# Value products of two attention steps issued together, with padded transposes of the negated maxima ahead of them

## The chip, the cores and the metric

The kernel runs on one core of a Trainium2 chip. The metric is device time in microseconds of one execution, the median of several runs.

## The reference

A language-model tower of depth one, on 2048 token ids. Each id is looked up in a token table and in a joined table of categories, and the two halves of 128 make a row h of 256 channels. Then

```python
h = h + attn(layernorm(h))      # 16 heads of 64, RMS-normed q and k
h = h + ffn(layernorm(h))       # three cycles of a coupling network on all rows
# attn, for head h, query i, key j <= i:
gate   = softplus(k . u_n / 8)
scores = q . k / 8 - (i - j) * softplus(omega[h]) * slope[h] * gate[j]
y      = softmax(scores) @ v
```

Inputs and output are float32. Only the attention stage is touched by the change.

## The kernel before

The program is written by hand for five engines, each with its own instruction list and semaphores between them. It has three stages: lookup, layer norm and the projections to queries, keys and values (TensorE, lines 931 to 999); attention; output projection and coupling network.

**Attention.** The heads are taken in eight pairs. A pair has 2048 queries in four blocks of 512, and a block b has 4(b+1) key tiles of 128; `STEPS` lists the 40 combinations (block, key tile) of a pair, so that a step is one key tile against one query block for both heads. The last four steps of a block lie on the diagonal: their scores are 512, 384, 256 and 128 columns wide. `bodies` runs two pairs (80 steps) per turn of a hardware loop, so 320 steps in all. All engines walk the same steps k, each in the order that its own `steps` writes out.

**TensorE** (`steps`, line 1041) does for each step and each of the two heads: the score product, in two matmuls that accumulate into one bank (lines 1058 and 1061; on the diagonal a mask product, line 1060, between them), and then one "maximum unit" (`max_unit`, line 1004, matmul at 1009): raw scores of a query tile against up to 512 keys, for a later block, whose only use is the row maximum. 80 maximum units per pair run 40 units ahead of the scores. Then come the value products of step k-2 (`pv`, line 1014, matmul at 1026): 64 rows of output for each head, one head in the upper and one in the lower half of the bank's partitions, float32, so that each uses half of the array's columns. Last comes what `misc_at(iv, k)` lists for the step. Of kind "sums" (`misc`, matmul at line 1038, at steps 7, 15, 27 and, for the block before, 3) are two products of ones with the accumulated probabilities, again of 64 rows each. Of kind "row" (step after 4, 20 and 32) is the transpose of the negated maxima (`transpose_rows`, line 1011, instruction at 1012): `nm`, 128 x 8 or 128 x 16 float16, is transposed to 8 or 16 rows of the bank MISC.

**ScalarE** (`steps`, line 793) turns each score unit into probabilities (line 808: exponential, from one of three score banks, `S_RING`, into one of ten slots of PB, `P_RING`). For "sums" it makes 1/sum by a logarithm (788) and an exponential (791), for "row" it copies the transposed rows out (774), and SyncE sends them by DMA to row 127 of B1, where the score products of the next block read them.

**VectorE** (`steps`, line 1393) reads the maximum units out of their two banks (`MX_RING`; `max_read`, line 1360: 1371 for plain units, 1368 with mask on the diagonal). At steps 4, 20 and 32 it negates the maxima of one or two blocks (`negate`, line 1373: reductions at 1377, scaling to float16 at 1380, the latter signalling `nm_ready`). Then it adds the first head's probabilities of step k-1 to `acc` (`add_up`, line 395: L412, or L409 for the first tile of a block), and scales a finished block's output (`output`, 1391).

**GpSimd** (`steps`, line 648) adds the second head's probabilities, step by step, with the same `add_up`. `add_up` waits for `exp_done`.

What sets the order around the change is only this handwritten order and these waits: maximum unit m waits for the read of m-2 (`mx_read`), a score unit for the exponential of three units before (`exp_done`), value products for both exponentials of their step, an exponential for `pv_done` and `sums` of five steps before, a transpose for `misc_read` (the bank MISC is free) and `nm_ready`, a product of sums for both `sums` semaphores.

Of the kernel before, what the change touches and what calls it, by code (L numbers as in the profile page):

```python
# [20 lines left out]
P = 128  # L21
# [14 lines left out]
NC = 5  # L36
MAX_ROW = P - 1
S_RING, MX_RING, P_RING = 3, 2, 10
WST = 4


# [22 lines left out]
def tower(nc, x, tok_table, op_table, var_table, const_table, struct_table, special_table,  # L64
# [5 lines left out]
    with ctx:  # L70
        def sb(name, shape, dt, where=ctx):
            return where.enter_context(nc.sbuf_tensor(name, shape, dt))
# [94 lines left out]
        bts = sb("bts", [P, 2, 2, NSTEP], F32, att)  # L167
        mxp = sb("mxp", [P, 2, NB, 2 * TPB, NB], F32, att)
        nmf = sb("nmf", [P, 2, TPB, 2], F32, att)
        nm = sb("nm", [P, 2, 2, TPB], F16, att)  # L170
        carry = sb("carry", [P, NMAX], F32, att)
        mrow = sb("mrow", [2 * 2 * TPB, P], F16, att)
        ones = sb("ones", [P, D], F32, att)
# [51 lines left out]
        def bank(n):  # L225
            return PS[:, n, :]
# [122 lines left out]
        def misc_at(iv, k):  # L349

            out = []
            for i, (at, kind, par, what) in enumerate(MISC_USES):
                before_all = isinstance(iv, int) and iv == 0 and par < 0
                no_next = isinstance(iv, int) and iv == LAST and kind == "row" and what == (0, 1) and par == 1
                if at == k and not before_all and not no_next:
                    out.append((i, kind, par, what))
            return out
# [37 lines left out]
        def add_up(e, eng, iv, k, hd):  # L395

            par, s_ = divmod(k, NSTEP)
            b, j = STEPS[s_]
            c0 = P * max(j - TPB * b, 0)
            done = iv * PER_BODY + k  # L400
            src = PB[:, (2 * k + hd) % P_RING, c0:]
            dst = acc[:, b % 2, hd, c0:]
            e.wait_ge(exp_done, done * 2 + hd + 1)
            if j == 0:

                if not (isinstance(iv, int) and iv == 0 and par == 0 and b < 2):
                    e.wait_ge(misc_done, sums_done(iv, par, b - 2) if b >= 2 else sums_done(iv, par - 1, b + 2))

                eng.tensor_tensor(dst, src, ones[:, 0:1].broadcast_to([P, BLK]), ALU.mult).then_inc(sums[hd], 1)  # L409
            else:  # L410
                e.wait_ge(sums[hd], done)
                eng.tensor_tensor(dst, dst, src, ALU.add).then_inc(sums[hd], 1)  # L412
# [503 lines left out]
        def _(e):  # L916
# [91 lines left out]
                q0 = BLK * b + P * qt  # L1008
                pe.matmul(dst, BM[:, hd, q0:q0 + P], A1[:, r, hd, BLK * c:BLK * c + n], start=True, stop=True).then_inc(mx_done, 1)  # L1009

            def transpose_rows(n):
                return pe.transpose(bank(MISC)[0:n, 0:P // 2].bitcast(F16), nm[:, 0:n // (2 * TPB), :, :].rearrange("p b h t -> p (b h t)"), ident16[:, :])

            def pv(iv, k):
                par, s_ = divmod(k, NSTEP)
                b, j = STEPS[s_]
                c0 = P * max(j - TPB * b, 0)
                q = iv * 2 + par
                if j == 0:
                    e.wait_ge(o_done, q * NB + (b + 1))  # L1020
                if j >= TPB * b and j % TPB == 0:
                    e.wait_ge(ld_v[b], q * 16 + 16)
                e.wait_ge(exp_done, iv * (2 * PER_BODY) + (2 * k + 2))
                for hd in range(2):
                    rows = slice(D * hd, D * (hd + 1))
                    last = pe.matmul(o_bank(b)[rows, c0:], V[:, j, rows], PB[:, (2 * k + hd) % P_RING, c0:],  # L1026
                                     start=j == 0, stop=j == block_tiles(b) - 1)
                last.then_inc(pv_done, 1)

            def misc(i, kind, iv, upar, what):  # L1030
                e.wait_ge(misc_read, iv * NMISC + (i + 1))
                if kind == "row":
                    e.wait_ge(nm_ready, iv * 6 + (3 * upar + {(2,): 2, (3,): 3, (0, 1): 4}[what]))
                    transpose_rows(2 * TPB * len(what)).then_inc(misc_done, 1)
                else:
                    for hd in range(2):
                        e.wait_ge(sums[hd], iv * PER_BODY + (NSTEP * upar + BLOCK_END[what]))
                        last = pe.matmul(bank(MISC)[D * hd:D * (hd + 1), :], ones[:, :], acc[:, what % 2, hd, :], start=True, stop=True)  # L1038
                    last.then_inc(misc_done, 1)

            def steps(iv, first, end):
                for k in range(first, end):
                    par, s_ = divmod(k, NSTEP)
                    b, j = STEPS[s_]
                    c0 = P * max(j - TPB * b, 0)
                    q = iv * 2 + par
                    if j == 0:
                        e.wait_ge(ld_b[b], q * 32 + 32)
                        e.wait_ge(mrow_in, q * 128 + {0: 64, 1: 64, 2: 96, 3: 128}[b])
                    if j >= TPB * b and j % TPB == 0:  # L1050
                        e.wait_ge(ld_a2[b], q * 16 + 16)
                    units = list(max_units(iv, k))
                    for hd in range(2):
                        unit = 2 * k + hd
                        at_least(e, exp_done, iv * (2 * PER_BODY) + (bank_before(unit) + 1))
                        dst = s_bank(unit)[:, c0:]
                        keys, queries = slice(P * j, P * (j + 1)), slice(BLK * b + c0, BLK * (b + 1))
                        pe.matmul(dst, A1[:, par, hd, keys], B1[:, hd, queries], start=True, stop=False)  # L1058
                        if j >= TPB * b:
                            pe.matmul(dst[:, 0:P], identb[:, :], mask_s[:, :], start=False, stop=False)  # L1060
                        pe.matmul(dst, A2[:, hd, keys], B2[:, hd, queries], start=False, stop=True).then_inc(s_done, 1)  # L1061
                        if hd < len(units):
                            at, mpar, m = units[hd]
                            if m == 0:
                                e.wait_ge(ld_a1[mpar], iv * 32 + 32 * (2 if par else 1))
                            if m in BLOCK_STARTS:
                                e.wait_ge(ld_bm[MAXES[m][0]], iv * 32 + 16 * (at // NMAX) + 16)
                            e.wait_ge(mx_read, iv * (2 * NMAX) + (at - 1))
                            max_unit(m, mpar)
                    if not (isinstance(iv, int) and iv == 0 and k < 2):  # L1070
                        pv(iv, k - 2)
                    for i, kind, upar, what in misc_at(iv, k):
                        misc(i, kind, iv, upar, what)

            e.wait_ge(consts, NCONST)
            e.wait_ge(ct_copied, 2)
# [4 lines left out]
                at_least(e, mx_read, m - 1)  # L1081
                max_unit(m, 0)
            e.wait_ge(nm_ready, 1)
            transpose_rows(2 * 2 * TPB).then_inc(misc_done, 2)
            bodies(e, steps)
            pv(LAST, PER_BODY - 2)
            pv(LAST, PER_BODY - 1)
# [109 lines left out]
        def _(e):  # L1197
# [157 lines left out]
            e.wait_ge(k_stored, 16 * (NT // 2))  # L1355
            e.wait_ge(v_stored[1], 16 * (NT // 2))
            e.wait_ge(c_stored, 16)
            v.memset(ones[:, :], 1.0).then_inc(o_done, 2)

            def max_read(m, r, count):  # L1360
# [32 lines left out]
            def steps(iv, first, end):  # L1393
                for k in range(first, end):
                    par, s_ = divmod(k, NSTEP)
                    units = list(max_units(iv, k))
                    for at, mpar, m in units:
                        max_read(m, mpar, iv * (2 * NMAX) + (at + 1))
                    last_pair = isinstance(iv, int) and iv == LAST and par == 1
                    if s_ in T_AT and not (last_pair and T_AT[s_] == (0, 1)):  # L1400
                        blocks = T_AT[s_]
                        reads = NMAX * par + LEAD + 2 * s_ + 2
                        if last_pair:
                            reads = min(reads, 2 * NMAX)
                        r = 1 - par if blocks == (0, 1) else par
                        rows = [i for i, use in enumerate(MISC_USES) if use[1] == "row" and use[0] <= k]
                        e.wait_ge(misc_done, iv * NMISC + (rows[-1] + 2 if rows else 1))
                        negate(r, blocks, iv * (2 * NMAX) + reads, iv * 8 + (dv0 + 2 + 4 * par + {4: 1, 20: 2, 32: 4}[s_]))
                    if not (isinstance(iv, int) and iv == 0 and k == 0):
                        add_up(e, v, iv, k - 1, 0)  # L1410
                    if k > 0:
                        for i, kind, upar, what in misc_at(iv, k - 1):
                            if kind == "sums":
                                output(iv, upar, what)

            bodies(e, steps)
            add_up(e, v, LAST, PER_BODY - 1, 0)
            output(LAST, 1, NB - 1)

            fd = Chain(ff_dve)  # L1420
# [123 lines left out]
```

## Time and profile before

| | us |
|---|---|
| median of three runs (lowest, highest) | 1173.09 (1172.34, 1174.35) |
| span of the profiled execution | 1172.2 |
| attention loop within it, about | 285 to 1015 |
| TensorE matmul busy | 1062.2 (91%) |
| VectorE busy | 941.9 (80%) |
| ScalarE busy | 662.1 (56%) |
| GpSimd busy | 599.2 (51%) |

The profile shows the span of the profiled execution; no separate device time stands beside it, and the span lies 0.9 us under the median. The mean granted TensorE clock of the whole span is 0.954 of full speed. Busy shares are averages over the three stages. In the chain of waits each stretch of the span belongs to the instruction that everything after it was waiting for. In a timeline each row gives start, duration, engine, line, operation and count; matmuls are pipelined, so that their durations overlap and their pace is read from start to start.

### The profile page before, as it was taken

How to read it: one execution, taken by the hardware profiler on the slowest of the kernel's cores; microseconds unless marked ns; L12 is line 12 of the kernel's file. 1: busy time of each engine (PE TensorE's matmuls, PEld its weight loads, DVE VectorE, ACT ScalarE, POOL GpSimd, SP SyncE). 2: the span in 40 equal slices, each digit the busy share in tenths (PEclk: the TensorE clock that was granted, in tenths of full speed). 3: DMA queues.
4: the chain of work that ended last, by engine and by line, in shares of the span. 5: the costliest groups of instructions: out<-in, count | busy, mean ns of one | idle time of the engine just before them, and what ended most of it. 6: DMA issues, size and time to landing. Idle time of an engine off the chain costs nothing.

```text
span 1172.2 us, 21634 instructions
## 1 busy us (share of the span) xinstructions
PE 1062.2 (91%) x5528; PEld 506.9 (43%) x5528; DVE 941.9 (80%) x2052; ACT 662.1 (56%) x1122; POOL 599.2 (51%) x480
## 2 busy tenths in 40 slices
PE   2599999825999999899999899999999999898997
PEld 1477777611333333233333333333333333397664
DVE  4789898756878988687988777988998997386798
ACT  3366666610555665456556456566566566555884
POOL 3789996500465455355455345545545545410354
PEclk9889999955999999999999999999999999999997
DMA  4134345363201301401401400220230110000002
GB/s 142 63 118 139 116 148 168 132 165 81 61 20 54 91 22 39 98 15 47 106 15 37 112 20 24 79 63 19 72 76 19 56 31 1 21 2 1 1 1 72
DMA packets 91590, 74.56 MB, mean 64 GB/s; under 512 B 9266, under 2 KB 86840, under 8 KB 91480
## 3 DMA queue, kind: packets, MB, share of 16 engines
q1 hardware_dynamic: 89944, 71.16, 21.3%
q0 software_dynamic: 1536, 2.11, 0.7%
q8 instruction: 47, 0.77, 0.3%
q14 instruction: 63, 0.52, 0.2%
HBM read 46.64 MB, written 27.61 MB: 63 GB/s over the span
## 4 chain that ended last, share of the span: by engine, by line
PE 75%; DVE 6%; issue 6%; DMA 4%; POOL 3%; ACT 3%; SPq 1%; DVEq 1%; ACTq 0%; POOLq 0%
PE PS L1026 24%; PE PS L1058 13%; PE PS L1009 10%; PE PS L1061 10%; PE PS L1105 4%; PE PS L931 4%; PE PS L1133 3%; PE PS L1038 2%; DMA qT_d<-STQ 2%; DMA E<-L_tok_special_table_dram,spec_ids 1%; PE PS L1144 1%; PE PS L1060 1%; DVE mxp L1371 1%; PE PS L939 1%; POOL KW L632 1%
## 5 line engine op out<-in xcount | busy, mean ns | idle before, releaser
L808 ACT ACTIVATE PB<-PS,bts 128x512 f32<-128x512 f32 (+3 forms) x640 | 383.1, 621 | 255.3 <-PE PS L1061 220.1
L412 POOL TENSOR_TENSOR acc<-acc,PB 128x512 f32<-128x512 f32 (+3 forms) x288 | 343.9, 1194 | 270.1 <-ACT PB L808 269.5
L1371 DVE TENSOR_REDUCE mxp<-PS 128x1 f32<-128x512 f32 x384 | 257.9, 686 | 93.8 <-PE PS L1009 92.5
L1026 PE MATMUL PS<-PB,V 128*64 128x512 f32 (+3 forms) x1280 | 304.5, 555 | 0.0
L1009 PE MATMUL PS<-A,BM 128*128 128x512 f16 (+3 forms) x640 | 229.4, 362 | 21.5 <-DMA BM<-qT_d 11.1
L1058 PE MATMUL PS<-B,A 128*128 128x512 f16 (+3 forms) x640 | 227.6, 356 | 12.8 <-issue 8.1
L412 DVE TENSOR_TENSOR acc<-acc,PB 128x512 f32<-128x512 f32 (+3 forms) x288 | 220.2, 765 | 16.7 <-ACT PB L808 15.6
L1061 PE MATMUL PS<-B,A 128*128 128x512 f16 (+3 forms) x640 | 224.4, 351 | 0.0
L1058 PEld LDWEIGHTS PS<-B,A 128*128 128x128 f16 x640 | 62.3, 97 | 248.0 <-ACT PB L808 165.0
L1368 DVE CUSTOM_DVE_ANT_0 PS<-PS,mask_m 128x128 f32<-128x128 f32 (+3 forms) x256 | 125.3, 495 | 21.3 <-issue 20.8
L1026 PEld LDWEIGHTS PS<-PB,V 128*64 128x64 f32 x1280 | 63.7, 135 | 108.5 <-issue 93.8
L1009 PEld LDWEIGHTS PS<-A,BM 128*128 128x128 f16 x640 | 63.2, 99 | 85.4 <-DVE mxp L1371 21.1
L409 POOL TENSOR_TENSOR acc<-PB,ones 128x512 f32<-128x512 f32 x32 | 33.6, 1050 | 128.6 <-ACT PB L808 128.6
L931 PE MATMUL PS<-wh,XH 128*128 128x512 f32 x192 | 82.5, 430 | 4.6 <-DVE QN L1306 3.4
L1061 PEld LDWEIGHTS PS<-B,A 128*128 128x128 f16 x640 | 63.2, 99 | 34.7 <-issue 1.4
L931 PE MATMUL PS<-wl,XH 128*128 128x512 f32 x192 | 77.8, 405 | 0.0
L931 PE MATMUL PS<-wh,XL 128*128 128x512 f32 x192 | 77.7, 405 | 0.0
L1060 PE MATMUL PS<-mask_s,identb 128*128 128x128 bf16 x256 | 56.6, 222 | 0.0
L632 POOL TENSOR_TENSOR KW<-KN,wqk 128x1024 f32<-128x1024 f32 x16 | 41.6, 2602 | 22.5 <-DVE KN L1306 22.0
L672 POOL TENSOR_TENSOR TL<-TT,TH 128x512 fp32r<-128x512 f32 x13 | 20.8, 1602 | 62.6 <-ACT TH L853 62.6
L931 PEld LDWEIGHTS PS<-wh,XH 128*128 128x128 f32 x192 | 37.7, 196 | 13.2 <-issue 4.7
L931 PEld LDWEIGHTS PS<-wh,XL 128*128 128x128 f32 x192 | 37.3, 194 | 9.2
(199 smaller groups left out, 1421.0 us busy)
## 6 DMA issues: line engine op xcount, KB each, us to landing
v_d<-VS SPq DMA_DIRECT2D x16, 512.0 KB, 2.6
qT_d<-STQ SPq DMA_DIRECT2D x8, 1024.0 KB, 6.0
kT_d<-STK SPq DMA_DIRECT2D x8, 1024.0 KB, 6.3
B<-qT_d SPq DMA_DIRECT2D x32, 256.0 KB, 3.6
A<-kT_d SPq DMA_DIRECT2D x32, 256.0 KB, 2.8
V<-v_d SPq DMA_DIRECT2D x32, 256.0 KB, 3.2
A<-kT_d SPq DMA_DIRECT2D x8, 512.0 KB
BM<-qT_d SPq DMA_DIRECT2D x32, 128.0 KB, 5.3
```

The source lines that it names most:

```text
L412: eng.tensor_tensor(dst, dst, src, ALU.add).then_inc(sums[hd], 1)
L632: g.tensor_tensor(KW[:, :, :], KN[:, :, :], wqk[:, :].rearrange("p (o d) -> p o d", o=1).broadcast_to([P, H, D]), ALU.mult).then_inc(kw_re ...
L808: a.activation(PB[:, unit % P_RING, c0:], s_bank(unit)[:, c0:], ACT.Exp, bias=bts[:, par, hd, s_:s_ + 1], scale=0.125).then_inc(exp_done, 1)
L931: last = pe.matmul(dst[:, ck, :], xs[:, r, half, :], ws[:, half, m, 512 * ck:512 * (ck + 1)], start=k == 0, stop=k == 5)
L1009: pe.matmul(dst, BM[:, hd, q0:q0 + P], A1[:, r, hd, BLK * c:BLK * c + n], start=True, stop=True).then_inc(mx_done, 1)
L1026: last = pe.matmul(o_bank(b)[rows, c0:], V[:, j, rows], PB[:, (2 * k + hd) % P_RING, c0:], start=j == 0, stop=j == block_tiles(b) - 1)
L1058: pe.matmul(dst, A1[:, par, hd, keys], B1[:, hd, queries], start=True, stop=False)
L1060: pe.matmul(dst[:, 0:P], identb[:, :], mask_s[:, :], start=False, stop=False)
L1061: pe.matmul(dst, A2[:, hd, keys], B2[:, hd, queries], start=False, stop=True).then_inc(s_done, 1)
L1105: last = pe.matmul(bank(t % 2)[:, 0:C], xs[:, t % 2, pair, :], ws[:, pair, :], start=k == 0 and pair == 0, stop=k == 2 and pair == NP - 1)
L1368: v.tensor_tensor_reduce(out=src, in0=src, in1=mask_m[:, BLK - n:], scale=1.0, scalar=3 * NEG, op0=ALU.add, op1=ALU.max, accum_out=to).the ...
L1371: v.tensor_reduce(to, src, AX.X, ALU.max).then_inc(mx_read, 1)
```

## The change

`steps` of TensorE issues value products only at odd k, those of steps k-3 and k-2 one after the other. The uses of kind "row" are issued ahead of them, those of kind "sums" behind them, as before. `nm` grows from 128 x 2 x 8 to 128 x 16 x 8 elements; the added part is set to zero once, and each transpose takes all 128 columns, so that it writes 128 rows of MISC (ScalarE copies 8 or 16 of them, as before). VectorE adds up at odd k only, the steps k-1 and k, behind its reads of the maxima of step k.

```diff
+PV_GROUP = 2
...
-        nm = sb("nm", [P, 2, 2, TPB], F16, att)
+        nm = sb("nm", [P, P // (2 * TPB), 2, TPB], F16, att)
...
-            def transpose_rows(n):
-                return pe.transpose(bank(MISC)[0:n, 0:P // 2].bitcast(F16), nm[:, 0:n // (2 * TPB), :, :].rearrange("p b h t -> p (b h t)"), ident16[:, :])
+            def transpose_rows():
+                return pe.transpose(bank(MISC)[:, 0:P // 2].bitcast(F16), nm[:, :, :, :].rearrange("p b h t -> p (b h t)"), ident16[:, :])
...
-                    if not (isinstance(iv, int) and iv == 0 and k < 2):
-                        pv(iv, k - 2)
-                    for i, kind, upar, what in misc_at(iv, k):
-                        misc(i, kind, iv, upar, what)
+                    uses = misc_at(iv, k)
+                    for i, kind, upar, what in uses:
+                        if kind == "row":
+                            misc(i, kind, iv, upar, what)
+                    if k % PV_GROUP == PV_GROUP - 1:
+                        for before in range(PV_GROUP + 1, 1, -1):
+                            if not (isinstance(iv, int) and iv == 0 and k < before):
+                                pv(iv, k - before)
+                    for i, kind, upar, what in uses:
+                        if kind == "sums":
+                            misc(i, kind, iv, upar, what)
...
+            e.wait_ge(bt_ready, NB)
+            ch.wait(e)
+            v.memset(nm[:, 2:, :, :], 0.0)
             v.memset(ones[:, :], 1.0).then_inc(o_done, 2)
...
-                    if not (isinstance(iv, int) and iv == 0 and k == 0):
-                        add_up(e, v, iv, k - 1, 0)
+                    if k % PV_GROUP == PV_GROUP - 1:
+                        for at in range(k - PV_GROUP + 1, k + 1):
+                            add_up(e, v, iv, at, 0)
...
             bodies(e, steps)
-            add_up(e, v, LAST, PER_BODY - 1, 0)
             output(LAST, 1, NB - 1)
```

## Rows read from the trace of the kernel before

**Rows 1.** The page: span, and busy time by engine.
```profile
span 1172.2 us, 21634 instructions
PE 1062.2 (91%) x5528; PEld 506.9 (43%) x5528; DVE 941.9 (80%) x2052; ACT 662.1 (56%) x1122; POOL 599.2 (51%) x480
```

**Rows 2.** The page: the chain that ended last, shares by engine.
```profile
PE 75%; DVE 6%; issue 6%; DMA 4%; POOL 3%; ACT 3%; SPq 1%; DVEq 1%; ACTq 0%; POOLq 0%
```

**Rows 3.** Busy time by stretch of the attention loop, with granted clock.
```profile
core 0: us, PE busy (x) PEld busy (x) DVE busy (x) ACT busy (x) POOL busy (x), PEclk, DMA share, GB/s
474.00:566.00 92.00, 87.14 (x428) 29.25 (x426) 73.14 (x185) 50.95 (x87) 47.34 (x39) 0.98 0.20 51
566.00:658.00 92.00, 92.00 (x467) 31.75 (x466) 79.76 (x204) 54.55 (x96) 47.95 (x42) 1.00 0.21 56
```

**Rows 4.** Timeline of TensorE, one wide step: start, duration, engine, line.
```profile
607.65 0.39 PE L1058 MATMUL PS<-B,A 128*128 128x512 f16 x1
...
608.74 0.38 PE L1009 MATMUL PS<-A,BM 128*128 128x512 f16 x1
609.04 1.08 PE L1026 MATMUL PS<-PB,V 128*64 128x512 f32 x4
610.06 0.39 PE L1058 MATMUL PS<-B,A 128*128 128x512 f16 x1
```

**Rows 5.** Timeline of TensorE, value products with sums behind them.
```profile
600.95 1.08 PE L1026 MATMUL PS<-PB,V 128*64 128x512 f32 x4
601.86 1.03 PE L1038 MATMUL PS<-acc,ones 128*64 128x512 f32 x4
602.82 0.39 PE L1058 MATMUL PS<-B,A 128*128 128x512 f16 x1
```

**Rows 6.** Timeline, weight loads of a transpose and of the product after it.
```profile
527.19 0.08 PEld L1012 LDWEIGHTS PS<-ident,nm 128*8 128x8 f16 x1 [0.81 <-issue]
...
527.34 0.10 PEld L1058 LDWEIGHTS PS<-B,A 128*128 128x128 f16 x1
```

**Rows 7.** Timeline around the negation of step 32 and its transpose.
```profile
639.81 1.33 ACT L808 ACTIVATE PB<-PS,bts 128x512 f32<-128x512 f32 x2 [1.07 <-PE PS L1061]
639.86 1.34 DVE L1371 TENSOR_REDUCE mxp<-PS 128x1 f32<-128x512 f32 x2 [0.45 <-PE PS L1009]
...
640.10 0.38 PE L1009 MATMUL PS<-A,BM 128*128 128x512 f16 x1
...
641.31 1.26 POOL L412 TENSOR_TENSOR acc<-acc,PB 128x512 f32<-128x512 f32 x1 [0.78 <-ACT PB L808]
...
641.51 1.16 DVE L1380 TENSOR_SCALAR nm<-nmf 128x8 f16<-128x8 f32 x2
...
643.66 0.22 PE L1012 MATMUL PS<-ident,nm 128*16 128x128 f16 x1
```

**Rows 8.** Timeline around the negation of step 20.
```profile
523.94 0.22 PE L1009 MATMUL PS<-A,BM 128*128 128x128 f16 x1
...
524.81 0.17 DVE L1380 TENSOR_SCALAR nm<-nmf 128x8 f16<-128x8 f32 x1
```

**Rows 9.** Waits in the attention loop: engine, line, releaser, us, times, longest.
```profile
PEld PS L1009 <- DVE mxp L1371: 8.2, 24, 0.8
...
PEld PS L1009 <- DVE mxp L1368: 3.2, 4, 1.8
```

**Rows 10.** Timeline, adds of VectorE and GpSimd.
```profile
638.72 0.69 DVE L412 TENSOR_TENSOR acc<-acc,PB 128x512 f32<-128x512 f32 x1
...
643.65 1.27 POOL L412 TENSOR_TENSOR acc<-acc,PB 128x512 f32<-128x512 f32 x1 [1.08 <-ACT PB L808]
...
644.01 1.46 DVE L412 TENSOR_TENSOR acc<-acc,PB 128x512 f32<-128x512 f32 x1
```

**Rows 11.** Timeline of ScalarE behind a product of sums.
```profile
602.94 0.60 ACT L788 ACTIVATE lnr<-PS 128x512 f32<-128x512 f32 x1 [0.98 <-PE PS L1038]
...
603.65 0.63 ACT L791 ACTIVATE R<-lnr 128x512 f32<-128x512 f32 x1
```

More of the change, by code:

```diff
@@ L1033, in misc @@
                     e.wait_ge(nm_ready, iv * 6 + (3 * upar + {(2,): 2, (3,): 3, (0, 1): 4}[what]))
-                    transpose_rows(2 * TPB * len(what)).then_inc(misc_done, 1)
+                    transpose_rows().then_inc(misc_done, 1)
                 else:
@@ L1083, in _ @@
             e.wait_ge(nm_ready, 1)
-            transpose_rows(2 * 2 * TPB).then_inc(misc_done, 2)
+            transpose_rows().then_inc(misc_done, 2)
             bodies(e, steps)
```

## The prediction

> **What bounds the kernel now.** I read the page's first two parts, then its chain of waits, then busy time by stretch, then the timeline of single steps. The span is 1172.2 us and TensorE is busy for 91% of it [rows 1]. The chain that ended last lies on TensorE for 75% [rows 2]. In the attention loop (from about 285 to 1015 us, 320 steps) TensorE is busy for the whole of a 92 us stretch at the full 2.4 GHz (granted clock 1.00) and VectorE for 79.8 us of it; another stretch has a hole of 5 us, on which the change has no hold [rows 3]. So TensorE sets the pace and VectorE follows with 87%: anything taken from TensorE counts until VectorE, or its exchange with GpSimd, comes last.
>
> **One wide step.** It runs from 607.65 to 610.06, 2.41 us [rows 4]. Six full-array products go at 0.22 apart (1.09 from the first to the last); the last starts at 608.74 and would be through at 608.96, but the value products (which use the array in two column halves) start at 609.04, and the next full-array product 1.02 after them. At 600.95 value products are followed by the two half-array products of the sums: full-array work resumes at 602.82, 1.87 later [rows 5]. One block alone takes 1.02, so the second adds 0.85. This is what a block costs by itself; the other 0.17 of the 1.02, and 0.09 ahead of it, belong to the change of shape and not to the block: 0.26 a step.
>
> **The change part by part.**
> *Value products in twos.* TensorE now issues the scores and maxima of an even and an odd step (a burst, below), then the value products of steps k-3 and k-2. 320 trips into half-array work become 160; the sums, all on odd steps (3, 7, 15, 27 of 40), still ride behind value products. Saved: 160 x 0.26 = 41.6 us.
> *Transposes.* 24 run now between value products and the next full-array product: 527.19 to 527.34, 0.15 each, of which 0.055 is columns (128, where 512 take 0.22) [rows 6]. Padded to 128 x 128 and put into full-array work each should take some 0.06: 24 x 0.1 = 2.4 us saved. The load grows from 8 or 16 columns to 128: the rows price this at 0.08 against 0.10, hidden beside products either way. The Trainium skill, "TensorE: Matmul & The Clock Gate", section "LDWEIGHTS (loading the stationary operand)", says the load takes its columns over 1.2 GHz; by that padding adds 0.1 us each and the 2.4 us are gone. The rows show 0.02 more, so I keep them.
> *The transposes' cover.* Here time goes back. The negated maxima are made by VectorE at steps 4, 20 and 32 and transposed a step later. Now two blocks of value products lie between; afterwards none. At 640.10 TensorE starts step 32's last maximum; the negation (L1380) stands from 641.51 to 642.67 although its kind takes 0.17 alone, because GpSimd adds from 641.31 to 642.57; the transpose starts at 643.66 [rows 7]. Without the block between, step 33 (six products, one of 128 columns only) ends 0.22 + 1.15 later, near 641.5; VectorE's and GpSimd's times don't move, since scores and exponentials of step 32 lie where they lay. TensorE then waits from 641.5 until 642.7, 1.2 us. At step 20 the last maximum is through at 524.0, step 21 (scores of 384 columns) takes 4 x 0.16 + 2 x 0.11 + 2 x 0.055 = 0.97 and so ends at 525.0; the negation ends at 524.98 [rows 8]: a tie, unless GpSimd is adding. I give this and step 4 together 0.2. Eight times 1.2 + 0.2 = 11 us. Lower bound 0, if the negation comes ahead of GpSimd's add; upper 24 x 1.2 = 29 us.
> *Reads of the maxima.* Two banks hold them, so product m waits for the read of m-2. TensorE waits for such reads now for 8.2 + 3.2 = 11 us in 28 places [rows 9]. In the new order four maxima come within 2.6 us (they came at two per 2.41), then none for 1.96. VectorE's reads take 0.61 to 0.68 (two in 1.34 at 639.86 [rows 7]), so four end about 3.3 to 3.5 after the burst began, and then two adds follow (L412, both steps' at once; 0.6 apart). VectorE and GpSimd adds exclude one another: VectorE's of 638.72 took 0.69; that of 644.01, behind GpSimd's of 643.65 to 644.92, took 1.46 and ended 0.55 after it [rows 10]. GpSimd's last add is due behind the burst's fourth exponential, four of 0.63 to 0.67 [rows 7] after the first score (through at 0.6): 0.6 + 2.5 + 0.2 = 3.3 us. That is a dead heat. If VectorE wins, its adds end at 4.5, before the next burst needs it at 5.4 (burst period 4.56). If it loses: 3.3 + 1.27 + 1.2 = 5.8, the reads are 0.4 late and the third maximum product, due 1.73 after the burst's start (6.29), waits until 5.8 + 0.61 + 0.06 (my estimate for the signal) = 6.47, near 0.2. So a wide burst loses 0.1 on the mean. Of 20 bursts per pair of heads four or so are narrow (score blocks of 256 and 128 columns: less TensorE time, the same four reads); each I give 0.4 to 0.5. Eight pairs: 8 x (16 x 0.1 + 4 x 0.45) = 27 us, against some 8 there already in the same places: 19 more. Bounds: 0 more, and 0.27 for every one of 150 bursts with maxima, 40 us.
> *ScalarE.* Behind each of 32 sums it runs a logarithm and an exponential, 0.60 and 0.63 us [rows 11], ahead of the next burst's first exponentials; the third score of a burst reuses the first bank of three, and comes at 1.3 with no value products between. Estimate 32 x 0.16 = 5 us; from 0 to 10.
> *Waits further off.* The P ring is 10 units, five steps; value products now trail by up to three, adds by one more: free. VectorE's add of an odd step now waits for that step's own exponential, which queues the next burst's reads behind it; this is in the race above. SyncE: the rows go out earlier, loads wait for the same counts, slack of a step. GpSimd's order is unchanged. The new memset and its two waits run once before attention, while TensorE waits for loads: under 0.2 us, hidden.
>
> **Sum.** -41.6 - 2.4 + 11 + 19 + 5 = -9. The profiled execution spans 1172.2, 0.9 below the median of 1173.09, so I apply the difference to the median: 1164.
>
> **Rivals.**
> *A, some of it is given back* (forecast, 0.42): 1155 to 1170.
> *B, nearly all stays* (0.18). VectorE wins the race and the burst's reads keep up; only the negation waits are left: -44 + 11, with up to 12 more, 1140 to 1153. For: VectorE has 13% to spare [rows 3]. Against: the dead heat.
> *C, nothing moves* (0.13): what is saved and what is waited for cancel within 2.3 us; the bound of 0.2% is what a measurement here can tell. It holds also the case that the change does not do what it says, if each value block kept its own entry and exit; [rows 5] speak against it.
> *D, VectorE's chain becomes the period* (0.27), slower. Place: the burst's end. GpSimd comes first every time and a read takes 0.68: 5.8 + 1.36 + 0.06 = 7.2 for the fourth product, due 6.94; the wide burst then lasts 4.56 + 0.27 = 4.83, what two steps last now. Nothing is gained there, and the narrow bursts (8 x 4 x 0.45 = 14), the negation waits (11) and ScalarE (5) stand against what bursts without maxima and the transposes save (10 x 0.26 + 2.4 = 5) and some 10 in middling bursts: +15 at its full, 1176 to 1190. It decides from 44 us of new waits on. The Trainium skill, "SBUF — State Buffer", section "SBUF: two separate sides", says that the pair of ports which VectorE and GpSimd share is locked for a whole instruction and the loser fully blocks. By that rule an add placed behind four reads can lose a full 1.27 us; the trace agrees in this one case, 1.46 against 0.69.
>
> **Numbers.** The time is A's, 1164. The range reaches into B, down to 1147, and into D, up to 1184; it leaves out half of B and two fifths of D, 0.2. Faster 0.60 (A and B), within 0.2% 0.13, slower 0.27.
>
> **What would show it.** Right: value products eight to a group with 1.87 between their start and the next full-array product; wide bursts of 4.6 to 4.75; TensorE waiting for L1380 ahead of the transposes, about 1 us at step 33; more waiting of L1009 for VectorE's reads; VectorE adds of 1.2 us and more behind GpSimd's. Wrong: a spacing between value blocks over 0.85, which takes the gain at its source; no wait at step 33; waits of L1009 unchanged at 11 us (then B), or wide bursts at 4.8 (then D).

## The result and the profile after

1227.55 us median (1225.62 to 1229.35) against 1172.71 for the kernel before on the same chip: ratio 1.0468, 95% interval 1.0449 to 1.0486. The change makes the kernel 55 us slower; the forecast was 1164, in the range 1147 to 1184. Rival D had the sign, and between a quarter and a third of the size (15 us, at most 17).

The page of the changed kernel, the lines that answer to [rows 1] and [rows 2]. Its line numbers are one higher than before up to about 1060 and 11 higher in VectorE's `steps`: 1026 is now 1027, 1058 is 1059, 1061 is 1062, 1009 is 1010, 1012 is 1013, 412 is 413, 808 is 809, 1371 is 1382, 1368 is 1379, 1380 is 1391.

```profile
span 1225.9 us, 21635 instructions
PE 1051.4 (86%) x5528; PEld 532.9 (43%) x5528; DVE 1010.7 (82%) x2053; ACT 647.9 (53%) x1122; POOL 602.5 (49%) x480
...
PE 46%; DVE 22%; issue 18%; DMA 4%; ACT 4%; POOL 3%; DVEq 2%; SPq 1%; ACTq 0%; POOLq 0%
```

TensorE's part of the chain fell from 75% to 46%, VectorE's rose from 6% to 22%. VectorE is 69 us busier with the same work; one group of the page carries most of it (busy, mean ns of one, idle before):

```profile
L413 DVE TENSOR_TENSOR acc<-acc,PB 128x512 f32<-128x512 f32 (+3 forms) x288 | 283.0, 983 | 18.6 <-ACT PB L809 11.2
```

Before, the same 288 adds took 220.2 us, 765 ns each:

```profile
L412 DVE TENSOR_TENSOR acc<-acc,PB 128x512 f32<-128x512 f32 (+3 forms) x288 | 220.2, 765 | 16.7 <-ACT PB L808 15.6
```

Who waited for whom in the attention loop (engine, line, releaser: us, times, longest), beside [rows 9]:

```profile
PEld PS L1010 <- DVE mxp L1382: 100.5, 172, 3.7
...
PE PS L1010 <- DVE mxp L1382: 45.6, 54, 3.2
...
PEld PS L1010 <- DVE mxp L1379: 25.1, 37, 2.4
...
PEld PS L1013 <- DVE nm L1391: 10.7, 16, 1.2
```

The weight loads of the maximum products (PEld) waited 11 us for VectorE's reads before, now 126. (The PE row counts the same waits again, as the matmuls saw them.)

**Where the gain is.** A wide burst, TensorE's timeline, answers to [rows 4]:

```profile
673.36 0.39 PE L1059 MATMUL PS<-B,A 128*128 128x512 f16 x1
...
675.63 0.38 PE L1010 MATMUL PS<-A,BM 128*128 128x512 f16 x1
...
675.94 1.94 PE L1027 MATMUL PS<-PB,V 128*64 128x512 f32 x8
...
677.81 0.39 PE L1059 MATMUL PS<-B,A 128*128 128x512 f16 x1
```

Two blocks of value products take 675.94 to 677.81, 1.87 us, as [rows 5] promised; the burst (number 17 below) lasts 4.45, the same two steps 4.66 before.

**Where it goes.** Burst 13 (steps 26 and 27) and the end of burst 12, all engines:

```profile
650.29 1.04 POOL L410 TENSOR_TENSOR acc<-PB,ones 128x512 f32<-128x512 f32 x1 [3.05 <-ACT PB L809]
...
650.84 1.03 DVE L410 TENSOR_TENSOR acc<-PB,ones 128x512 f32<-128x512 f32 x1
651.20 0.39 PE L1059 MATMUL PS<-B,A 128*128 128x512 f16 x1
...
651.46 1.54 POOL L413 TENSOR_TENSOR acc<-acc,PB 128x512 f32<-128x512 f32 x1
651.64 0.38 PE L1010 MATMUL PS<-A,BM 128*128 128x512 f16 x1
...
651.91 1.64 DVE L413 TENSOR_TENSOR acc<-acc,PB 128x512 f32<-128x512 f32 x1
...
653.48 0.68 DVE L1382 TENSOR_REDUCE mxp<-PS 128x1 f32<-128x512 f32 x1
...
654.21 0.39 PE L1010 MATMUL PS<-A,BM 128*128 128x512 f16 x1 [1.22 <-DVE mxp L1382]
```

Read it by ends. GpSimd's first add ends at 651.33; VectorE's first, which stood behind it, at 651.87. GpSimd's second has asked since 651.46 and runs next, to 653.00; VectorE's second, asked for at 651.91, comes after it and ends at 653.55. Its two adds have cost VectorE 2.7 us instead of 1.2. The first maximum product of the burst lies ready since 652.0 and is read from 653.48 on; the third, which needs that bank, starts 1.22 us late.

Burst by burst, worked out from the starts of the first score product of every even step, fourth pair of heads (the second and the sixth agree within 0.2; the first, the last two and the pairs behind a loop turn, the third and the fifth, differ by more; "adds single" is x_adds_single, "value pairs" x_pv_pairs_only):

```
burst             0    1    2    3    4    5    6    7    8    9   10   11   12   13   14   15   16   17   18   19   sum
before         3.71 4.62 3.74 5.71 4.72 3.66 3.70 5.62 4.83 4.82 4.44 3.66 3.44 5.46 4.71 4.82 4.82 4.66 4.62 3.81  89.6
changed        3.45 6.14 3.64 7.03 4.56 4.44 3.45 6.47 4.71 5.07 4.51 3.97 3.22 6.60 4.65 5.15 5.76 4.45 4.50 4.14  95.9
adds single    3.46 5.06 3.63 6.32 4.55 4.25 3.45 5.37 4.70 4.74 4.25 4.36 3.22 5.21 4.65 4.82 5.76 4.45 4.36 4.02  90.6
value pairs    3.46 5.06 3.54 6.41 4.55 4.26 3.45 5.37 4.71 4.74 4.18 4.43 3.22 5.20 4.66 4.81 4.65 4.80 4.36 4.03  89.9
selected       3.45 4.62 3.64 5.76 4.55 3.66 3.44 5.37 4.71 4.74 4.25 3.72 3.22 5.21 4.66 4.81 4.73 5.23 4.36 3.71  87.8
GpSimd short*  3.71 4.62 3.66 5.73 4.73 3.66 3.70 5.62 4.82 4.82 4.37 3.65 3.43 5.47 4.71 4.82 4.73 4.65 4.62 3.71  89.2
 with pairs    3.45 4.90 3.55 5.72 4.55 3.92 3.44 5.37 4.71 4.56 4.13 3.82 3.21 5.21 4.66 4.56 4.51 4.44 4.36 4.02  87.1
```

(* the kernel before with short GpSimd adds; the rows from the third on are the experiments.) Bursts 0, 6, 12 and 17 give back 0.21 to 0.26, near the 0.26 worked out for one change of shape. Bursts 1, 3, 7 and 13 lose 0.85 to 1.5 each. The last three follow bursts 2, 6 and 12, in which wide scores of a new block meet the narrow value products of the old one, so that four wide exponentials, and two wide adds for each engine, fall into 3.2 to 3.6 us.

**The transpose of step 33**, answers to [rows 7]:

```profile
669.91 2.61 POOL L413 TENSOR_TENSOR acc<-acc,PB 128x512 f32<-128x512 f32 x2 [1.64 <-ACT PB L809]
...
670.08 0.39 PE L1010 MATMUL PS<-A,BM 128*128 128x512 f16 x1
...
670.33 0.94 DVE L1391 TENSOR_SCALAR nm<-nmf 128x8 f16<-128x8 f32 x2
...
671.33 0.23 PE L1013 MATMUL PS<-ident,nm 128*128 128x128 f16 x1 [0.86 <-DVE nm L1391]
```

The last product ahead of it is through at 670.30, the negation ends with GpSimd's first add, and the transpose starts 1.0 us later: the wait that the forecast put here at 1.2.

### The profile page after: what moved, and what is told of

Same layout as the page of the kernel before. It is cut to its first block, busy times and chain, and to the rows that moved or that the text cites. A ratio compares the mean times of both kernels' runs of the same rounds, so it can differ in the third digit from the quotient of the medians.

```text
span 1225.9 us, 21635 instructions
## 1 busy us (share of the span) xinstructions
PE 1051.4 (86%) x5528; PEld 532.9 (43%) x5528; DVE 1010.7 (82%) x2053; ACT 647.9 (53%) x1122; POOL 602.5 (49%) x480
## 4 chain that ended last, share of the span: by engine, by line
PE 46%; DVE 22%; issue 18%; DMA 4%; ACT 4%; POOL 3%; DVEq 2%; SPq 1%; ACTq 0%; POOLq 0%
PE PS L1027 13%; DVE mxp L1382 7%; PE PS L1010 7%; PE PS L1059 6%; DVE acc L413 5%; PE PS L1062 5%; PE PS L1113 4%; PE PS L932 3%; PE PS L1141 3%; PE PS L1039 2%; DVE acc L410 2%; DMA qT_d<-STQ 2%; DMA E<-L_tok_special_table_dram,spec_ids 1%; DVE mxp L1379 1%; PE PS L1152 1%
## 5 line engine op out<-in xcount | busy, mean ns | idle before, releaser
L809 ACT ACTIVATE PB<-PS,bts 128x512 f32<-128x512 f32 (+3 forms) x640 | 370.1, 622 | 293.2 <-PE PS L1062 263.0
L1382 DVE TENSOR_REDUCE mxp<-PS 128x1 f32<-128x512 f32 x384 | 253.5, 685 | 84.4 <-PE PS L1010 74.2
L413 DVE TENSOR_TENSOR acc<-acc,PB 128x512 f32<-128x512 f32 (+3 forms) x288 | 283.0, 983 | 18.6 <-ACT PB L809 11.2
L1027 PE MATMUL PS<-PB,V 128*64 128x512 f32 (+3 forms) x1280 | 273.3, 548 | 0.2
L1027 PEld LDWEIGHTS PS<-PB,V 128*64 128x64 f32 x1280 | 78.6, 137 | 118.9 <-issue 75.5
L789 ACT ACTIVATE lnr<-PS 128x512 f32<-128x512 f32 x32 | 19.1, 597 | 72.7 <-PE PS L1039 72.7
L673 POOL TENSOR_TENSOR TL<-TT,TH 128x512 fp32r<-128x512 f32 x13 | 20.8, 1606 | 62.5 <-ACT TH L854 62.5
```

Of the source, the lines that this page charges most:

```text
L809: a.activation(PB[:, unit % P_RING, c0:], s_bank(unit)[:, c0:], ACT.Exp, bias=bts[:, par, hd, s_:s_ + 1], scale=0.125).then_inc(exp_done, 1)
L1382: v.tensor_reduce(to, src, AX.X, ALU.max).then_inc(mx_read, 1)
```

## The experiments

The first two times in each are the medians of the kernel and of the kernel before on the same chip. Theory P ("port" in the expectations): VectorE's and GpSimd's adds exclude one another and go by turns, so that each of two adds in a row lets one of GpSimd's go first, and VectorE reads the maxima late. Rival B (banks): four maxima per burst are too many for two banks, whatever the adds. Rival T: the transposes' wait.

**x_adds_single**: single adds, all else as changed.

```diff
-                    if k % PV_GROUP == PV_GROUP - 1:
-                        for at in range(k - PV_GROUP + 1, k + 1):
-                            add_up(e, v, iv, at, 0)
+                    if not (isinstance(iv, int) and iv == 0 and k == 0):
+                        add_up(e, v, iv, k - 1, 0)
...
             bodies(e, steps)
+            add_up(e, v, LAST, PER_BODY - 1, 0)
```

> The changed kernel with VectorE's adds put back to one per step (step k-1 at step k); value products and transposes stay as changed. Theory P (port): VectorE's two adds in a row each have to let a GpSimd add go first, which keeps VectorE from reading the maxima; with single adds at most one is lost per step, so most of the 54 us comes back: 1170 to 1185 us. Rival B (banks): four maxima in a burst against two banks is enough by itself, however the adds lie: then it stays above 1210. Rival T (transposes): the waits for the negation are the loss; then it stays above 1210 too.

1180.35 against 1171.88, ratio 1.0073 (1.0056 to 1.009). 47 of the 55 us are back, by moving 320 adds of one engine and nothing else, where B and T alone would have stayed above 1210. The group of VectorE's adds, beside 283.0 us and 983 ns:

```profile
L413 DVE TENSOR_TENSOR acc<-acc,PB 128x512 f32<-128x512 f32 (+3 forms) x288 | 236.6, 822 | 12.8 <-ACT PB L809 11.9
```

**x_rows_behind**: the padded transposes behind the value products, adds paired.

```diff
-                    for i, kind, upar, what in uses:
-                        if kind == "row":
-                            misc(i, kind, iv, upar, what)
                     if k % PV_GROUP == PV_GROUP - 1:
...
+                    for i, kind, upar, what in uses:
+                        if kind == "row":
+                            misc(i, kind, iv, upar, what)
                     for i, kind, upar, what in uses:
                         if kind == "sums":
```

> The changed kernel with the padded transposes moved behind the value products, adds and value products paired as changed. Theory P: the wait ahead of the transposes (10.7 + 7.4 us in the waits of the changed kernel, eight long ones) goes, but VectorE is late anyway and the next burst pays part of it: 1217 to 1226 us. Rival T: the transposes' wait carries the loss: below 1195. Rival B: as P.

1222.75 (one run) against 1171.88. The wait is gone (burst 16 falls from 5.76 to 4.73 us) and half of it comes back in burst 17 (4.45 to 4.96). T as the main cause falls.

**x_before_adds_paired**: the reverse, the kernel before with paired adds only.

```diff
-                    if not (isinstance(iv, int) and iv == 0 and k == 0):
-                        add_up(e, v, iv, k - 1, 0)
+                    if k % 2 == 1:
+                        for at in range(k - 2 + 1, k + 1):
+                            add_up(e, v, iv, at, 0)
...
             bodies(e, steps)
-            add_up(e, v, LAST, PER_BODY - 1, 0)
```

> The kernel before with one thing changed: VectorE adds steps k-1 and k together at odd k; value products, transposes and the spread of the maxima stay as before. Theory P: pairing the adds alone costs, since each of the two lets a GpSimd add go first: 1195 to 1215 us against 1173. Rival B: the maxima come two per step as before, so nothing or little: 1170 to 1180.

1197.12 (one run) against 1171.88: pairing the adds costs 25 us even where the maxima come two per step.

```profile
L412 DVE TENSOR_TENSOR acc<-acc,PB 128x512 f32<-128x512 f32 (+3 forms) x288 | 280.9, 975 | 23.4 <-ACT PB L808 15.6 <-DVE acc L412 0.5
```

The mean is 975 ns, that of the changed kernel. Rival B alone can't do this.

**x_gp_short**: the changed kernel, GpSimd's adds cut to 64 columns except for a block's first key tile, so that most of the second head's sums is left out.

```diff
             else:
                 e.wait_ge(sums[hd], done)
+                if hd == 1:
+                    dst, src = dst[:, 0:64], src[:, 0:64]
                 eng.tensor_tensor(dst, dst, src, ALU.add).then_inc(sums[hd], 1)
...
```

> The changed kernel with GpSimd's adds cut to 64 columns, except for a block's first key tile, where it adds one to the full width: most of the second head's softmax sums is left out. VectorE's work and all orders are as in the changed kernel. Theory P: with GpSimd's adds nearly gone nothing holds VectorE's adds, VectorE's L413 falls from a mean of 983 ns to below 700, the waits for reads of the maxima fall to a third: 1145 to 1165 us. Rival B: four reads per burst against two banks still wait: above 1200.

1172.78 (one run) against 1171.88. VectorE's adds are the fastest of all runs here, and 55 us are gone:

```profile
L415 DVE TENSOR_TENSOR acc<-acc,PB 128x512 f32<-128x512 f32 (+3 forms) x288 | 175.6, 610 | 23.7 <-ACT PB L811 16.5
```

But the time missed the expected 1145 to 1165: the loads of the maximum products still wait 77 us (62.5 and 14.7), where a third of 126 was expected. So something of rival B is true beside P. Nor is all of it turns: two adds in a row also hold up the reads by their own length. Burst 13 of this kernel lasts 5.65 us. It lasts 5.21 in the kernels with single adds below, and 6.60 in the changed kernel. Of the loss of 1.39, then, 0.44 is the pairing by itself and 0.95 needs GpSimd's full adds.

**x_half_reads_grouped**: the changed kernel, with reads of 256 columns for the maximum products without mask; half of those keys are left out of the maxima.

```diff
-                    v.tensor_reduce(to, src, AX.X, ALU.max).then_inc(mx_read, 1)
+                    v.tensor_reduce(to, src[:, 0:BLK // 2], AX.X, ALU.max).then_inc(mx_read, 1)
```

> The changed kernel, in which VectorE reads only the first 256 of 512 columns of each maximum product without mask: half of those keys are left out of the maxima. Everything else as changed, adds paired. VectorE is spared 384 x 0.27 = 100 us. Theory P: VectorE's adds still wait for GpSimd's (L413 stays near 980 ns), but the shorter reads make up much of it: 1180 to 1200 us. Rival B (reads and banks alone): the loss goes altogether, below 1165.

1191.96 (one run) against 1173.67. Half of the reading buys 36 us, less than short adds of the other engine (55). VectorE's adds got slower still:

```profile
L413 DVE TENSOR_TENSOR acc<-acc,PB 128x512 f32<-128x512 f32 (+3 forms) x288 | 305.4, 1060 | 18.6 <-ACT PB L809 11.2
```

**x_pv_pairs_only**: both edits above, single adds and transposes behind.

> Value products paired and nothing else: VectorE's adds single as before, the (padded) transposes behind the value products. Theory P with the transposes' wait as a second, smaller loss: burst 16 (steps 32 and 33) falls from 5.76 to about 4.75 us, the burst behind it gains 0.3 to 0.5, so 0.5 us less per pair of heads than with single adds alone: 1174 to 1179 us (1180.35 with the transposes ahead). If the transposes' wait were a full loss of its own: 1170 to 1172. If it were nothing: 1180.

1174.54 against 1173.67, ratio 1.0006 (0.9994 to 1.0017): no difference. But the padding is in this kernel too, and padding alone gains 2.0 us (x_before_padded, below: 1171.65 on the same chip). Against that kernel the pairing of value products costs 2.9 us. Burst 16 fell by 1.1, burst 17 took 0.35 of it.

**x_gp_short_before** and **x_gp_short_pairs**: what the pairing is worth with GpSimd out of the way (most of the second head's sums is left out in both). The first is the kernel before with padded transposes and the short adds, the second x_pv_pairs_only with the short adds.

> The kernel before with padded transposes, and GpSimd's adds cut to 64 columns except for a block's first key tile, where one is added (most of the second head's sums is left out). The base for the next kernel. VectorE is hardly ever late in the kernel before, so little: 1160 to 1170 us.

> As the one ahead, and with value products in pairs (adds single, transposes behind). The difference of the two is what pairing value products is worth when GpSimd does not get in VectorE's way. Theory P: the price of a change of shape is 0.25 us and 160 go; what stays against it is the burst of four reads itself: 15 to 30 us below the one ahead. If the saving itself were small (the change of shape is not what costs): under 8 us.

1169.82 and 1157.36: 12.5 us, short of the 15 expected. By bursts it is 17 us (8 x 2.1); the profiled executions lie 14.0 apart, and of the 3 us between, 0.7 went at the two loop turns and 1.3 in the first and the last pair of heads. In the table 15 of 20 bursts gain, most of them 0.2 to 0.26, and bursts 1, 5, 11 and 19 lose 0.17 to 0.31: the ones with narrow scores, three of them of 3.7 us, which hold the same four reads. TensorE waits for reads there, as in burst 1 (L1012 is the maximum product in this kernel, L1381 the masked read):

```profile
565.82 0.39 PE L1012 MATMUL PS<-A,BM 128*128 128x512 f16 x1 [0.20 <-DVE mxp L1381]
```

That is rival B's part.

**x_before_padded**: the kernel before, transposes padded in place.

> The kernel before with the transposes padded to 128 columns and left in their place behind the value products. My term of 0.1 us for each of 24: 1169 to 1171 against 1172. If the load of 128 columns counted in full, nothing: 1172.

1171.65 against 1173.67, ratio 0.9983 (0.9973 to 0.9993): 2.0 us.

**x_selected** and **x_selected2**: single adds, and value products in pairs only in the bursts named. In x_selected transposes are ahead in paired bursts and behind in the others, in x_selected2 behind in all, and burst 17 is left out of the list.

```diff
+PAIRED = (0, 2, 4, 6, 7, 8, 9, 10, 12, 13, 14, 17, 18)
...
+                    paired = s_ // 2 in PAIRED
+                    if paired:
+                        for i, kind, upar, what in uses:
+                            if kind == "row":
+                                misc(i, kind, iv, upar, what)
+                    for before in ((3, 2) if k % 2 else ()) if paired else (2,):
+                        if not (isinstance(iv, int) and iv == 0 and k < before):
+                            pv(iv, k - before)
...
```

> Adds single; value products paired, with transposes ahead, only in bursts 0, 2, 4, 6 to 10, 12 to 14, 17 and 18 of 20, those that were shorter than before with single adds. In the others (1, 3, 5, 11, 15, 16, 19) value products stay per step with the transposes behind. Theory P (the change of shape costs 0.25 us, and it is kept where VectorE is not late): the bursts' differences measured with single adds add up to -2.4 us per pair of heads, so 1150 to 1160 us against 1172. Rival: VectorE's lag is carried over from burst to burst, and the unpaired bursts pay for it: 1165 to 1175.

> As the kernel with selected bursts, but bursts 16 and 17 both per step, and all transposes behind the value products. Bursts 16 and 17 lasted 4.72 + 5.23 us there and 4.73 + 4.65 in the kernel before with padding: 0.5 us less per pair of heads, and 0.1 in burst 2: 1154 to 1159 us. If VectorE's lag only moves elsewhere: 1160 to 1163.

1160.96 against 1173.67, ratio 0.9889 (0.9873 to 0.9906), and 1160.26 against 1173.28, ratio 0.989 (0.9873 to 0.9906). Both are some 13 us faster than the kernel before. The first misses its range by 1 us; burst 17 lasts 5.23 where it lasted 4.66 before. The second was to repair that and missed: bursts 16 and 17 last 4.73 and 4.65, but burst 18 went from 4.36 to 4.86, and the load of a maximum product waits 0.60 for VectorE there. VectorE's lag moved on to the next paired burst, as the rival figure, 1160 to 1163, had it.

## Why the prediction was wrong

*The price of the change of shape* was right: 0.26 a step from [rows 4] and [rows 5], 0.21 to 0.26 in the bursts where nothing comes in between, and two value blocks in 1.87. The 41.6 us that it adds up to were kept in no run.

*The transposes' padding* was right: 2.4 worked out, 2.0 measured (0.8 to 3.2). The load of 128 columns did not count in full.

*The transposes' cover*: the wait is there, 1.0 us at step 33 where 1.2 was said. As a term it was too large, 11 against 4 to 5 (paired adds, one run) and 6 to 8 us (single adds, kernels on two chips): taking it away lets VectorE's lateness show in the next burst.

*Reads of the maxima*, given 19 us with a bound of 40, is the step that failed. The sentence was: "If it loses: 3.3 + 1.27 + 1.2 = 5.8". It let one GpSimd add go ahead and then both of VectorE's run on. The trace of burst 13 shows turns: GpSimd, VectorE, GpSimd, VectorE, so two adds in a row cost up to 2 x 1.27 of waiting; in burst 13 they took 2.7 us where 1.2 was reckoned. Pairing the adds costs 47 us in the new order (x_adds_single) and 25 in the old (x_before_adds_paired). It is worst in bursts 3, 7 and 13, behind the short ones, and in burst 1: these last 1.1 to 1.8 us more than they should with the gain of 0.25; the forecast gave the worst ones 0.45. If the 41.6 us were saved in full, the term that was put at 19 came to some 85 to 90, an estimate: the 55 measured, with 42 and 2 saved, less 5 for the transposes, 3 for ScalarE (below) and up to 6 at the loop turns. That the add of an odd step now stands ahead of the next burst's reads was seen, and called part of the race; it was the greater part. A second part is there without GpSimd's adds too: in the narrow bursts four reads don't fit (x_gp_short_pairs).

The Trainium skill, "SBUF — State Buffer", section "SBUF: two separate sides", has whichever of the two engines starts first hold the shared pair for its whole instruction. The trace agrees: in burst 13 each add ends only after the one of the other engine that asked first, and the means of the same adds are 610 ns beside short GpSimd adds, 822 single and 983 paired.

*ScalarE* was given 5 us, and the traces show some 3. It is the fourth score of a burst that comes late, not the third as the prediction has it: it needs the bank of the first, whose exponential stands behind the logarithm and the exponential of the sums. In burst 14 of the changed kernel it starts 0.18 late:

```profile
659.88 0.10 PEld L1059 LDWEIGHTS PS<-B,A 128*128 128x128 f16 x1 [0.38 <-ACT PB L809]
```

In bursts 2, 4 and 8 of that trace it is 0.13, 0.07 and 0.13, and x_gp_short_pairs shows the same. Of the rivals D named the place and the condition, GpSimd ahead every time, but reckoned it with the same single turn and so stopped at +15.

In x_gp_short_pairs 12.5 us were kept of 41.6. By the table, against 0.26 for every burst, some 16 us are missing in bursts 1, 5, 11 and 19, 5 in bursts 2, 4, 8 and 14 behind the sums, and 2 in burst 3; the rest lies outside the regular pairs of heads. That the first part is reads alone was not tested by a run of its own. Open too is how the 47 us of the paired adds divide over all bursts between turns and the length of two adds; the split is known for burst 13.

## What to carry to other kernels

Moving work of one engine into pairs moves its partners' work too; when two engines exclude one another, count the turns, not the sum: two operations in a row each wait for one of the other's. Undo each companion edit alone: here a pairing that cost some 3 us was hidden under an add order that cost 47. And a reorder with a fixed gain per place can be kept where the rest has room, burst by burst (0.989). A table of burst lengths shows where to begin, but it does not promise the time: both kernels made from it missed their range by about 1 us, because the lag moved on to other bursts.

## What the runs showed of the hardware

The holes at the loop turns were taken for fixed, and in this profile they are longer. Busy time by stretch with the granted clock (PEclk) of the changed kernel, behind the hole at 500, beside [rows 3]:

```profile
core 0: us, PE busy (x) PEld busy (x) DVE busy (x) ACT busy (x) POOL busy (x), PEclk, DMA share, GB/s
...
500.00:504.00 4.00, 0.79 (x4) 0.21 (x3) 0.69 (x1) 0.97 (x2) 0.00 (x0) 1.00 0.32 64
504.00:508.00 4.00, 2.04 (x5) 0.33 (x3) 2.89 (x6) 2.26 (x5) 2.85 (x2) 0.51 0.05 16
508.00:512.00 4.00, 3.39 (x10) 1.15 (x12) 3.58 (x8) 0.69 (x1) 0.88 (x1) 0.50 0.07 24
512.00:515.00 3.00, 3.00 (x11) 0.69 (x8) 0.94 (x1) 0.00 (x0) 0.39 (x1) 0.62 0.00 0
```

TensorE stood nearly still for 4 us (0.79 busy), then waited on reads for half of the next 4, and worked at 1.2 GHz until past 512. Eight value products took 3.68 us there:

```profile
510.11 3.68 PE L1027 MATMUL PS<-PB,V 128*64 128x512 f32 x8
```

The kernel before, the stretch behind the same hole:

```profile
484.00:488.00 4.00, 3.52 (x13) 1.24 (x13) 0.23 (x1) 0.99 (x2) 0.00 (x0) 0.57 0.62 115
```

It is back at 1.00 from 488 on:

```profile
488.00:492.00 4.00, 2.45 (x11) 0.58 (x9) 2.23 (x5) 1.78 (x4) 2.53 (x2) 1.00 0.10 20
```

By the burst lengths, bursts 2 and 3 of the third and fifth pair of heads last 20.4 and 20.2 us against 10.7 in other pairs, 9.7 and 9.5 more; before it was 6.7 and 7.0. So some 5.5 of the 55 us lie at the two loop turns of these two profiles, where the new waits on reads lie against a hole and the slower clock lasts longer. That the change causes them is not shown: over the thirteen profiles of this case the same figure runs from 5.5 to 9.8, and x_gp_short_before, whose issue order is the old one, has 7.0 and 9.8.
